# First cross attention of a Flamingo block: weights divided ahead of their transposition, values stationary, copies moved to VectorE

## The chip, the cores and the metric

One Trainium2 chip, all 8 cores. Every core runs the same program on one of eight sequences (data parallel, no exchange between cores). The metric is the device time of the slowest core, in microseconds. All arithmetic but the warm-up matmuls and one mask is float32.

## What is computed

A gated block: cross attention to a context of 77 tokens, six layers of local attention with feed-forward, a second cross attention, and a mixture of eight experts. The change touches the first of these, on one sequence of 128 tokens of width 128, with 16 heads of 64:

```python
x = x + jnp.tanh(g_xattn[0]) * _L0_xattn_ref(_layernorm(x, axis=-1), ctx_512, Wq, Wk, Wv, Wo, bo)

def _L0_xattn_ref(q, kv, Wq, Wk, Wv, Wo, bo):
    qh = (q @ Wq).reshape(B, N, NUM_HEADS, HEAD_DIM).transpose(0, 2, 1, 3)
    kh, vh = ...  # kv @ Wk, kv @ Wv, split the same way
    scores = jnp.einsum('bhnd,bhmd->bhnm', qh, kh) * scale
    attn = jax.nn.softmax(scores, axis=-1)
    out = jnp.einsum('bhnm,bhmd->bhnd', attn, vh)
    return out.transpose(0, 2, 1, 3).reshape(B, N, INNER) @ Wo + bo
```

## The kernel before

The program is written engine by engine: each engine has its own list of steps, and semaphores (`t_sb`, `p_sb`, `o_sb` ...) tie them together. The program is eight blocks: block 0 is the first cross attention, blocks 1 to 6 are the local layers, block 7 (`LAST`) is the second cross attention; the experts follow. In each attention the 16 heads go in `G` = 8 groups of `GH` = 2 heads. A step is a function of a block and a group. For each block a table (`FIRST_PLAN`, `LOCAL_PLAN`, `SECOND_PLAN`) holds a due time for every step and group, and `due` sorts the steps of an engine by it: the numbers fix nothing but the order in which an engine issues its steps. An engine works through its list strictly in that order, so a step that waits holds up all behind it.

A group of block 0 passes through these steps (engine in brackets):

1. `project` (TensorE): the queries of two heads, turned, into PSUM; `copy_qk` (ScalarE) copies them to `queries_t`.
2. `scores` (TensorE, L583), 128 queries by 2 x 77 keys; `minimum` (VectorE, L1129) finds each row's minimum of the negated scores.
3. `exponent` (ScalarE, L878), one instruction for each head, to `probs`.
4. `transpose_probs` (TensorE, L600), two transpositions into the one PSUM bank `PT`; `copy_probs` (ScalarE, L886) to `probs_t`.
5. `weigh_values` (TensorE, L623): `probs_t` is the stationary operand, the values of a head with a column of ones behind them (65 columns) the moving one. The column of ones gives each row's sum of weights. All groups write one PSUM bank (`PV`), so group g waits until group g-1 is divided (`o_sb`).
6. `invert_sums` and `divide_heads` (VectorE, L1139 and L1151): the heads are divided by the sums, to `heads_out`.
7. `transpose_heads` (TensorE, L636); `copy_heads` (ScalarE, L900) to `heads_t`.
8. `output` (TensorE, L657): accumulates the eight groups in bank `Y`. After the last, `gated` (VectorE, L1205) adds the result to the residual, and the norm of the first local layer begins.

Beside these stand `project_keys` (L463) and `project_values` (L538, two instructions of 512 columns) on the context, the key copies, `keep_warm` (L477, matmuls on zeros, two ahead of each of three steps of the last group), and `gates` and `bias`. Every float32 matmul shows as two records in the trace, a transposition as one.

Of the kernel before, what the change touches and what calls it, by code (L numbers as in the profile page):

```python
# [23 lines left out]
ALU = mybir.AluOpType  # L24
# [4 lines left out]
P = 128  # L29
CTX, CD = 77, 64  # L30
H, HD, HC = 16, 64, 8
G, GH = 8, 2
# [23 lines left out]
WARM = {"start": 9, "keys": 8, "queries": 5, "values": 2, "drain": 2, "last_weights": 1, "second_norm": (4, 1, 1, 1),  # L56
# [53 lines left out]
def evenly(first, later):  # L110
# [7 lines left out]
    "project_keys": (6300, 7156),  # L118
    "project_values": (9614, 11509),
    "project": (8400, 10228, 11081, 12000, 13091, 13538, 14672, 15935),  # L120
    "mask": (11294, 12620, 13304, 14457, 14927, 16148, 17379, 18610),
    "scores": (11295, 12621, 13305, 14458, 14928, 16149, 17380, 18611),
    "transpose_probs": (12835, 14244, 15186, 16363, 17594, 18825, 19776, 21073),
    "weigh_values": (13816, 15400, 16631, 17862, 19093, 20324, 21556, 22787),
    "transpose_heads": (15828, 17273, 18290, 19521, 20966, 22154, 23215, 24018),
    "output": (17059, 18397, 20752, 21287, 22261, 23322, 24125, 24713),
    "copy_input": (5123,),
    "copy_keys": (7433, 8289),
    "copy_values": (11187, 12725),
    "copy_qk": (9934, 11679, 11871, 13216, 14126, 15036, 16122, 17836),  # L130
    "exponent": (12221, 13666, 14298, 15384, 16466, 17204, 18395, 19626),
    "copy_probs": (13388, 14758, 15844, 16926, 18116, 19347, 20256, 21554),
    "copy_heads": (16294, 17664, 18855, 20534, 21832, 22527, 23588, 24391),
    "gates": (19026,),
    "copy_odd_keys": (7433, 12096),
    "minimum": (11871, 13197, 13881, 15034, 15504, 16725, 17956, 19187),
    "invert_sums": (14511, 16095, 17326, 18557, 19788, 21019, 22251, 23482),
    "divide_heads": (14724, 16308, 17539, 18770, 20001, 21232, 22464, 23695),
    "bias": (23893,),
# [77 lines left out]
def build(nc, t, out):  # L217
    ctx = ExitStack()
    with ctx:
# [56 lines left out]
        values_a = sb("values_a", [CTX, H, HD + 1])  # L276
# [16 lines left out]
        rsum = sb("rsum", [P, 2, GH])  # L293
        heads_out = sb("heads_out", [P, 2, GD])
# [142 lines left out]
        def _(pe):  # L437
# [148 lines left out]
            def transpose_probs(blk, g):  # L586
# [761 lines left out]
```

## Times and profile before

| | us |
|---|---|
| three runs | 244.04, 244.53, 245.68 |
| median | 244.53 |
| profiled execution | 244.9 |
| its span on the slowest core (core 3) | 243.0 |
| spans of the eight cores | 241.7 to 243.0 |
| busy: TensorE / its weight loads / VectorE / ScalarE / GpSimd | 235.0 / 185.4 / 149.6 / 159.8 / 95.4 |
| first attention, from the first key projection to the gated sum | 7.29 to 27.50 |

The profile is one execution on the slowest core, times in us from the span's start. A busy time of TensorE is not the work it does, since matmuls overlap and their ends are modelled: how long an instruction keeps the engine is better read from where the next one starts. "Idle before" says how long an engine had nothing to do ahead of an instruction and what ended that.

### The profile page before, as it was taken

To read this page: it belongs to the slowest core of one execution; us is meant where nothing else is said; L and a number is where in the kernel's file an instruction comes from. 1 tells how busy PE (TensorE), PEld (TensorE's weight loads), DVE (VectorE), ACT (ScalarE), POOL (GpSimd) and SP (SyncE) were. 2 spreads that over 40 slices of the span, in tenths; PEclk is the share of its full clock that TensorE was granted. 3 is DMA by queue.
4 is the path that set the end of the run, shared out by engine and by line. 5 is a ranking of instruction groups with operands and counts; after the bars stand their busy time and mean duration, and the time that the engine had idled before them with its cause. 6 is when DMAs were issued, how large, how long until landed. Compare 5 with 4: busy or idle time off the path is not lost.

```text
span 243.0 us, 5324 instructions; the slowest of 8 cores (241.7 to 243.0 us)
## 1 busy us (share of the span) xinstructions
PE 235.0 (97%) x1526; PEld 185.4 (76%) x1526; DVE 149.6 (62%) x515; ACT 159.8 (66%) x543; POOL 95.4 (39%) x118
## 2 busy tenths in 40 slices
PE   7999999999999999999999999999999998999996
PEld 2588566988479876899569985798658975959995
DVE  2044479744996469944897459954798453525342
ACT  2197269955999469975899559985699672822210
POOL 4035069500996039800695009910497000000000
PEclk9999999999999999999999999999999999979999
DMA  6999999999243000700016000420000000000000
GB/s 123 245 276 315 298 394 320 321 341 323 96 144 132 0 3 0 257 5 3 3 29 232 0 0 5 166 93 3 0 4 0 3 0 3 3 0 3 0 3 11
DMA packets 5999, 25.25 MB, mean 104 GB/s; under 512 B 828, under 2 KB 2172, under 8 KB 5330
## 3 DMA queue, kind: packets, MB, share of 16 engines
q1 hardware_dynamic: 5458, 24.29, 31.3%
q10 hardware_dynamic: 512, 0.61, 0.8%
q8 instruction: 13, 0.21, 0.4%
q14 instruction: 16, 0.13, 0.2%
HBM read 24.83 MB, written 0.07 MB: 102 GB/s over the span
## 4 chain that ended last, share of the span: by engine, by line
PE 59%; issue 22%; DVE 9%; POOL 7%; ACT 1%; DVEq 0%; POOLq 0%; ACTq 0%
PE ps L583 8%; PE ps L623 7%; PE ps L477 6%; PE ps L757 6%; PE ps L600 4%; PE ps L552 4%; POOL rnorm L982 4%; PE ps L657 4%; PE ps L528 3%; PE ps L767 3%; POOL rot_cos L975 2%; PE ps L720 2%; DVE rot_sin L1094 2%; PE ps L636 2%; DVE turned L1118 2%
## 5 line engine op out<-in xcount | busy, mean ns | idle before, releaser
L982 POOL TENSOR_TENSOR rnorm<-sumsq,minus_half 128x4 f32<-128x4 f32 x48 | 51.1, 1066 | 32.5 <-DVE sumsq L1101 32.1
L878 ACT ACTIVATE probs<-ps,row_min 128x128 f32<-128x128 f32 (+1 forms) x128 | 37.6, 361 | 1.6 <-DVE row_min L1129 1.3
L967 POOL TENSOR_TENSOR rstd<-moments,minus_half 128x1 f32<-128x1 f32 x10 | 5.6, 556 | 76.7 <-DVE moments L1171 49.0
L1129 DVE TENSOR_REDUCE row_min<-ps 128x2 f32<-128x256 f32 (+1 forms) x64 | 25.1, 393 | 16.4 <-PE ps L583 14.8
L583 PE MATMUL ps<-keys_t,queries_t 128*128 128x256 f32 x96 | 31.0, 405 | 0.0
L975 POOL TENSOR_TENSOR rot_cos<-rot_cos,rot_sin 128x256 f32<-128x256 f32 x42 | 30.3, 726 | 0.0
L528 PE MATMUL ps<-wqkv,x_shift_t 128*128 128x256 f32 x96 | 27.2, 386 | 0.2 <-DVE half_gate L1068 0.2
L868 ACT ACTIVATE keys_t<-ps 64x128 f32<-64x128 f32 x96 | 25.8, 269 | 0.6
L886 ACT ACTIVATE probs_t<-ps 128x256 f32<-128x256 f32 (+1 forms) x64 | 23.2, 383 | 3.9 <-PE ps L600 2.6
L623 PE MATMUL ps<-values,probs_t 128*128 128x65 f32 x192 | 25.7, 267 | 0.0
L623 PEld LDWEIGHTS ps<-values,probs_t 128*128 128x128 f32 x192 | 25.2, 191 | 0.6
L600 PE MATMUL ps<-const,probs 128*128 128x128 f32 (+1 forms) x128 | 25.1, 279 | 0.0
L836 ACT ACTIVATE squares<-ps 128x256 f32<-128x256 f32 x48 | 18.4, 384 | 7.6 <-PE ps L528 7.0
L1101 DVE TENSOR_REDUCE sumsq<-squares 128x4 f32<-128x256 f32 x48 | 19.7, 411 | 5.0 <-ACT squares L836 5.0
L1118 DVE SCALAR_TENSOR_TENSOR turned<-rnorm,rot_cos 128x256 f32<-128x256 f32 x48 | 20.3, 423 | 3.3 <-POOL rnorm L982 3.3
L552 PE MATMUL ps<-const,turned 128*128 128x128 f32 x96 | 19.9, 289 | 2.1 <-DVE turned L1118 1.7
L477 PE MATMUL ps<-warm 128*128 128x512 bf16 x55 | 18.4, 448 | 2.0 <-DVE warm L1265 1.2
L528 PEld LDWEIGHTS ps<-wqkv,x_shift_t 128*128 128x128 f32 x96 | 16.3, 190 | 5.0 <-issue 3.2
L1094 DVE TENSOR_TENSOR rot_sin<-ps,sin_tab 128x256 f32<-128x256 f32 x48 | 19.9, 414 | 0.0
L900 ACT ACTIVATE heads_t<-ps 128x128 f32<-128x128 f32 x56 | 14.3, 281 | 8.5 <-PE ps L636 7.8
L657 PE MATMUL ps<-wo_w,heads_t 128*128 128x128 f32 x96 | 19.8, 294 | 0.0
L1081 DVE TENSOR_TENSOR rot_cos<-ps,cos_tab 128x256 f32<-128x256 f32 x48 | 19.4, 415 | 0.0
(166 smaller groups left out, 448.4 us busy)
## 6 DMA issues: line engine op xcount, KB each, us to landing
wqkv<-in_wqkv SPq DMA_DIRECT2D x5, 1536.0 KB, 27.4
wqkv<-in_experts SPq DMA_DIRECT2D x8, 768.0 KB, 5.4
wo_w<-in_wo_w SPq DMA_DIRECT2D x6, 853.0 KB, 18.1
wqkv<-in_wqkv SPq DMA_DIRECT2D x2, 512.0 KB, 13.3
w_full<-in_w_full SPq DMA_DIRECT2D x6, 128.0 KB, 25.8
row<-in_row SPq DMA_DIRECT2D x1, 578.0 KB, 12.0
wkv_a<-in_wkv_a SPq DMA_DIRECT2D x2, 256.0 KB, 5.2
wqo_a<-in_wqo_a ACTq DMA_DIRECT2D x2, 256.0 KB, 8.9
```

The costliest lines, as they stand in the source:

```text
L477: pe.matmul(ps[:, bank, :], warm16[:, 0:P], warm16[:], start=True, stop=True)
L528: pe.matmul(projected(blk, g), x_shift_t[:], wqkv[:, l % SLOTS, 2 * GD * g:2 * GD * (g + 1)], start=True, stop=True).then_inc(qk_ps, 1)
L552: tr = pe.transpose(ps[:, bank(blk, "transpose_qk", g), j * P:j * P + P], turned[:, m % 2, j * P:j * P + P], ident)
L583: pe.matmul(ps[:, bank(blk, "scores", g), 0:GH * keys], left, right, start=not 0 < blk < LAST, stop=True)\
L600: tr = pe.transpose(ps[0:keys, bank(blk, "transpose_probs", g), h * P:h * P + P], probs[:, n % 2, h, 0:keys], ident)
L623: mm = pe.matmul(ps[:, bank(blk, "weigh_values", g), h * width:(h + 1) * width], probs_t[0:keys, n % 2, h, :], source[0:keys, GH * g + h, ...
L657: pe.matmul(ps[:, Y, 0:P], heads_t[:, n % 2, :], right, start=(g == 0), stop=(g == G - 1)).then_inc(y_ps, 1)
L868: copy = act.activation(keys_t[r, n % 2, h, :], ps[r, bank(blk, "transpose_qk", g), P:2 * P], ACT.Copy)
L878: act.activation(probs[:, n % 2, h, 0:keys], found, ACT.Exp, bias=row_min[:, n % 2, h:h + 1], scale=-1.0).then_inc(p_sb, 1)
L975: pool.tensor_tensor(*sum_of(m), ALU.add).then_inc(ad_sb, 1)
L982: pool.tensor_tensor(rnorm[:, m % 2], sumsq[:, m % 2], minus_half[:], ALU.pow).then_inc(rn_sb, 1)
L1118: dve.scalar_tensor_tensor(turned[:, m % 2].rearrange("p (h d) -> p h d", d=HD), rnorm[:, m % 2].unsqueeze(2).to_broadcast([P, 2 * GH, HD] ...
```

## The change

Block 0 alone is rewritten; six lines elsewhere follow from it, and one constant changes in the last block.

- ScalarE's `exponent` also gives each row's sum (`accum_out`, to `totals`). On VectorE, `invert_totals` inverts the two sums of a group and `scale_probs` multiplies the weights of each head by theirs, 128 x 77 in place. The transpositions of the weights wait for that (`o_sb`).
- `weigh_first`: the values (77 x 64) are the stationary operand, the turned weights (77 x 128) the moving one. The two heads of a group land in PSUM partitions 0 to 63 and 64 to 127, already turned. Groups alternate between two banks. The columns of ones, `divide_heads` and `transpose_heads` are gone from block 0.
- `copy_queries` and `copy_turned` (VectorE) take the place of ScalarE's `copy_qk` and `copy_heads`.
- A new `FIRST_PLAN`. Two of the warm-up matmuls ahead of the last group go, since their step is gone.
- In the last block, two warm-up matmuls instead of one stand ahead of the last `weigh_values`.

```diff
-WARM = {..., "drain": 2, "last_weights": 1, ...
+WARM = {..., "drain": 2, "last_weights": 2, ...
...
-    "weigh_values": (13816, 15400, 16631, 17862, 19093, 20324, 21556, 22787),
-    "transpose_heads": (15828, 17273, 18290, 19521, 20966, 22154, 23215, 24018),
+    "weigh_values": (16613, 17547, 18327, 19022, 20947, 22179, 22898, 23592),
...
-                    "weigh_values": (PV, T)[g % 2 if blk else 0], "transpose_heads": T}[name]
+                    "weigh_values": (PV, T)[g % 2], "transpose_heads": T}[name]
...
             def transpose_probs(blk, g):
...
+                if blk == 0:
+                    pe.wait_ge(o_sb, n + 1)
                 for h in range(GH):
-                    pe.wait_ge(p_sb, GH * n + h + 1)
+                    if blk > 0:
+                        pe.wait_ge(p_sb, GH * n + h + 1)
...
+            def weigh_first(g):
+                pe.wait_ge(pt_sb, g + 1)
+                if g == 0:
+                    pe.wait_ge(va_sb, 2)
+                if g >= 2:
+                    pe.wait_ge(ht_sb, g - 1)
+                for h in range(GH):
+                    mm = pe.matmul(ps[HD * h:HD * h + HD, bank(0, "weigh_values", g), 0:P], values_a[:, GH * g + h, :],
+                                   probs_t[0:CTX, g % 2, h, :], start=True, stop=True)
+                mm.then_inc(pv_ps, 1)
...
+                    if blk == 0:
+                        act.activation(probs[:, n % 2, h, 0:keys], found, ACT.Exp, bias=row_min[:, n % 2, h:h + 1],
+                                       scale=-1.0, accum_out=totals[:, n % 2, h:h + 1]).then_inc(p_sb, 1)
+                        continue
...
+            def copy_queries(blk, g):
+                dve.wait_ge(t_ps, g + 1)
+                if g >= 2:
+                    dve.wait_ge(s_ps, g - 1)
+                dve.tensor_scalar(queries_t[:, g % 2, :], ps[:, QK + g % 2, 0:P], -HD ** -0.5, None, ALU.mult).then_inc(t_sb, 1)
+            def invert_totals(blk, g):
+                dve.wait_ge(p_sb, GH * (g + 1))
+                dve.reciprocal(rsum[:, g % 2], totals[:, g % 2]).then_inc(rs_sb, 1)
+            def scale_probs(blk, g):
+                dve.wait_ge(rs_sb, g + 1)
+                for h in range(GH):
+                    scaled = dve.tensor_scalar(probs[:, g % 2, h, 0:CTX], probs[:, g % 2, h, 0:CTX], rsum[:, g % 2, h:h + 1],
+                                               None, ALU.mult)
+                scaled.then_inc(o_sb, 1)
+            def copy_turned(blk, g):
+                dve.wait_ge(pv_ps, g + 1)
+                if g >= 2:
+                    dve.wait_ge(y_ps, g - 1)
+                dve.tensor_copy(heads_t[:, g % 2, :], ps[:, bank(0, "weigh_values", g), 0:P]).then_inc(ht_sb, 1)
```

What the new table does to the order shows in three places. On TensorE, from the end of the key projections on, before (`warm` is the warm-up, L519 the queries, L538 the values, L583 the scores):

```order
L463 MATMUL ps<-ctx_t,wkv_a 128x77 x8
L477 MATMUL ps<-warm 128x512 x5
L519 MATMUL ps<-x_t,wqo_a 128x128
L477 MATMUL ps<-warm 128x512 x2
L538 MATMUL ps<-wkv_a,ctx_t 77x512
L519 MATMUL ps<-x_t,wqo_a 128x128 x2
L583 MATMUL ps<-head_keys_a,queries_t 128x154
```

The same place in the changed kernel:

```order
L463 MATMUL ps<-ctx_t,wkv_a 128x77 x8
L477 MATMUL ps<-warm 128x512 x2
L538 MATMUL ps<-wkv_a,ctx_t 77x512
L477 MATMUL ps<-warm 128x512 x5
L519 MATMUL ps<-x_t,wqo_a 128x128 x2
L583 MATMUL ps<-head_keys_a,queries_t 128x154 x2
L519 MATMUL ps<-x_t,wqo_a 128x128 x2
L538 MATMUL ps<-wkv_a,ctx_t 77x512
```

The first values move ahead of the first queries, the first two scores stand together. At the end of block 0 TensorE has in the changed kernel (L614 is `weigh_first`, L603 the transposition of weights, L669 the output; L482 is filler behind the block):

```order
L614 MATMUL ps<-probs_t,values_a 64x128 x2
L603 MATMUL ps<-const,probs 77x128 x2
L614 MATMUL ps<-probs_t,values_a 64x128 x2
L669 MATMUL ps<-wqo_a,heads_t 128x128
L477 MATMUL ps<-warm 128x512 x2
L614 MATMUL ps<-probs_t,values_a 64x128 x2
L669 MATMUL ps<-wqo_a,heads_t 128x128
L477 MATMUL ps<-warm 128x512 x2
L669 MATMUL ps<-wqo_a,heads_t 128x128
L482 MATMUL ps<-wqo_a 128x512 x2
```

Every weighing stands between instructions of other shapes, and no turning of heads is left. On VectorE, the middle of block 0 before was a minimum, an inversion and a division for each group (L1129, L1139, L1151); in the changed kernel it reads (L1077 inverts sums, L1083 scales weights, L1163 is the minimum, L1073 copies queries, L1091 copies turned heads):

```order
L1077 RECIPROCAL rsum<-totals 128x2
L1083 TENSOR_SCALAR probs<-probs,rsum 128x77 x2
L1163 TENSOR_REDUCE row_min<-ps 128x2
L1077 RECIPROCAL rsum<-totals 128x2
L1091 COPY heads_t<-ps 128x128
L1083 TENSOR_SCALAR probs<-probs,rsum 128x77 x2
L1163 TENSOR_REDUCE row_min<-ps 128x2
L1073 TENSOR_SCALAR queries_t<-ps 128x128
L1091 COPY heads_t<-ps 128x128
```

Two copies and two scalings for each group have joined the inversion and the minimum, and one division has gone.

## Rows read from the trace of the kernel before

**Rows 1.** The profile's page, its first line.

```profile
span 243.0 us, 5324 instructions; the slowest of 8 cores (241.7 to 243.0 us)
```

**Rows 2.** Stretches: from:to, length, busy PE, PEld, DVE, ACT, POOL; clock, DMA share, GB/s.

```profile
16.00:19.00 3.00, 3.00 (x27) 2.94 (x27) 1.88 (x7) 2.98 (x13) 2.96 (x4) 1.00 1.00 301
...
213.00:216.00 3.00, 2.98 (x10) 1.33 (x9) 1.21 (x6) 1.76 (x3) 0.00 (x0) 0.61 0.00 0
216.00:219.00 3.00, 2.98 (x16) 2.18 (x15) 0.66 (x3) 0.00 (x0) 0.55 (x1) 0.82 0.00 0
```

**Rows 3.** Timeline, block 0 and VectorE in layer 1: start, length, instruction [idle before, releaser].

```profile
14.58 0.38 PE L600 MATMUL ps<-const,probs 128*77 128x128 f32 x2
...
20.99 0.63 PE L623 MATMUL ps<-values_a,probs_t 77*128 77x65 f32 x4
...
22.30 0.63 PE L623 MATMUL ps<-values_a,probs_t 77*128 77x65 f32 x4 [0.25 <-DVE heads_out L1151]
...
27.01 0.38 PE L657 MATMUL ps<-wqo_a,heads_t 128*128 128x128 f32 x2
...
27.50 0.35 DVE L1205 SCALAR_TENSOR_TENSOR resid<-ps,tgate,resid_bias 128x128 f32<-128x128 f32 x1 [1.11 <-PE ps L657]
...
35.47 0.75 DVE L1081 TENSOR_TENSOR rot_cos<-ps,cos_tab 128x256 f32<-128x256 f32 x2
```

**Rows 4.** Chain of work, in order: start, time until the next piece, records.

```profile
17.81 0.22 PE ps L519 x2
18.03 0.26 PE ps L583 x2
18.29 0.22 PE ps L600 x2
...
19.87 0.44 PE ps L623 x4
20.31 0.12 PE ps L636
20.42 0.22 PE ps L657 x2
...
212.28 0.23 PE ps L477
212.51 0.44 PE ps L623 x4
```

**Rows 5.** Timeline of TensorE around the first value projection, records apart.

```profile
10.76 0.38 PE L477 MATMUL ps<-warm 128*128 128x512 bf16 x1
11.07 0.65 PE L538 MATMUL ps<-wkv_a,ctx_t 64*77 64x512 f32 x1
...
11.56 0.59 PE L538 MATMUL ps<-wkv_a,ctx_t 64*77 64x512 f32 x1
12.08 0.38 PE L519 MATMUL ps<-x_t,wqo_a 128*128 128x128 f32 x1
```

**Rows 6.** Groups by line, shapes apart: busy us, mean ns, idle before.

```profile
L878 ACT ACTIVATE probs<-ps,row_min 128x77 f32<-128x77 f32 x16 | 4.3, 321 | 0.0
L886 ACT ACTIVATE probs_t<-ps 77x256 f32<-77x256 f32 x8 | 3.0, 378 | 1.3 <-PE ps L600 1.1
L1129 DVE TENSOR_REDUCE row_min<-ps 128x2 f32<-128x154 f32 x8 | 2.6, 319 | 5.9 <-PE ps L583 5.7
L1151 DVE TENSOR_TENSOR heads_out<-ps,rsum 128x128 f32<-128x128 f32 x8 | 2.3, 291 | 0.3
L1139 DVE RECIPROCAL rsum<-ps 128x2 f32<-128x2 f32 x8 | 1.4, 170 | 4.2 <-PE ps L623 4.2
...
L1177 DVE TENSOR_SCALAR centred_t<-ps,small 128x128 f32<-128x128 f32 x6 | 2.1, 350 | 5.1 <-PE ps L707 5.1
L1228 DVE TENSOR_SCALAR pair_w<-pair_w,half_gate 128x1 f32<-128x1 f32 x1 | 0.2, 205 | 0.0
L926 ACT ACTIVATE table_call<-tgate 128x1 f32<-128x1 f32 x6 | 1.2, 203 | 0.1
```

More of the change, by code:

```diff
@@ L54 @@
 KEYS = [CTX] + [P] * DEPTH + [CTX]
-WARM = {"start": 9, "keys": 8, "queries": 5, "values": 2, "drain": 2, "last_weights": 1, "second_norm": (4, 1, 1, 1),
+WARM = {"start": 9, "keys": 8, "queries": 5, "values": 2, "drain": 2, "last_weights": 2, "second_norm": (4, 1, 1, 1),
         "second_queries": 2, "second_scores": 3, "expert_norm": (4, 1, 1, 2)}
@@ L136 @@
[L136 to L139, printed above, removed]
+    "project_keys": (7200, 8056),
+    "project_values": (9300, 13350),
+    "project": (9914, 11767, 12880, 13136, 14417, 15062, 15971, 16185),
+    "mask": (12409, 12623, 14104, 15275, 16398, 17332, 18754, 19878),
+    "scores": (12410, 12624, 14105, 15276, 16399, 17333, 18755, 19879),
@@ new lines @@
+    "transpose_probs": (14848, 15757, 17119, 18113, 19451, 20413, 21722, 22684),
+    "weigh_values": (16613, 17547, 18327, 19022, 20947, 22179, 22898, 23592),
+    "output": (19665, 20199, 20733, 21375, 21965, 23326, 24020, 24610),
+    "copy_input": (5123,),
+    "copy_keys": (8333, 9189),
+    "copy_values": (10873, 14644),
+    "exponent": (13336, 13990, 15607, 16539, 17877, 18872, 20210, 21172),
+    "copy_probs": (15329, 16261, 17599, 18593, 19932, 20893, 22202, 23164),
+    "gates": (17193,),
@@ L140 @@
+    "copy_odd_keys": (8333, 9189),
+    "copy_queries": (12087, 12301, 13467, 13670, 15461, 15852, 18208, 18723),
+    "minimum": (12986, 13242, 14836, 16050, 16989, 17983, 19331, 20455),
+    "invert_totals": (14105, 14759, 16376, 17308, 18646, 19641, 20979, 21941),
+    "scale_probs": (14318, 15061, 16589, 17583, 18921, 19854, 21192, 22154),
+    "copy_turned": (17385, 18406, 20254, 20733, 21642, 22874, 23593, 24287),
+    "bias": (24485,),
 }
@@ L606, in weigh_values @@
                 pe.wait_ge(pt_sb, n + 1)
-                if 0 < blk < LAST:
+                if blk < LAST:
                     bank_read(blk, "weigh_values", g)
-                elif blk == LAST:
+                    if blk == 1 and g == 0:
+                        pe.wait_ge(ones_sb, 2)
+                    pe.wait_ge(v_sb, VB * (blk - 1) + GH * g // VH + 1)
+                else:
                     if g >= 2:
                         pe.wait_ge(o_sb, n - 1)
-                elif n >= 1:
-                    pe.wait_ge(o_sb, n)
-                if blk == 0 and g == 0:
-                    pe.wait_ge(va_sb, 2)
-                    pe.wait_ge(ones_sb, 4)
-                elif 0 < blk < LAST:
-                    pe.wait_ge(v_sb, VB * (blk - 1) + GH * g // VH + 1)
-                elif blk == LAST and g == 0:
-                    pe.wait_ge(vc_sb, 1)
-                source = values_a if blk == 0 else values_c if blk == LAST else values
+                    if g == 0:
+                        pe.wait_ge(vc_sb, 1)
+                source = values_c if blk == LAST else values
                 for h in range(GH):
```

46 lines of the change are left out of this document (14 added, 32 removed).

## The prediction, made before the changed kernel ran

> **What bounds the kernel now.** The span of the slowest core is 243.0 us [rows 1] of an execution of 244.9 us; what lies around the span is 1.9 us. The change sits in the first attention, so I read that stretch before anything else. The table of stretches comes first: from 16 to 19 us TensorE is busy 3.00 of 3.00 us, ScalarE 2.98, VectorE only 1.88, and the clock is at its upper level, 2.4 GHz [rows 2]. The reader should see two full engines and one with a third of its time left. Since a busy TensorE can still be waiting, I then look at the chain of work: there each piece ends where the next begins, and it runs through TensorE almost without a break. That gives what an instruction really keeps the engine: 0.22 us for a query projection (L519), an output (L657) or a pair of turnings (L600), 0.26 for scores (L583), 0.44 for the weighing of two heads (L623), 0.12 for the turning of heads (L636) [rows 4]. The timeline shows what holds the late groups: group 4 is weighed at 20.99, group 5 at 22.30, 1.31 us apart, and the second had to wait for the division of the first, since both write one bank [rows 3]. At the end the last output starts at 27.01 and the gated sum at 27.50 [rows 3]. Nothing behind that sum is waiting for anything but this chain, so what the stage gains by 27.50 us is what the kernel gains.
>
> **The work that goes from TensorE.** Eight turnings of heads at 0.12 us [rows 4] are 0.96 us, and two warm-up matmuls at 0.23 [rows 4] are 0.46: together 1.4 us less. On ScalarE 16 copies go; it is then not the fullest engine unless the row sums are dear (below). On VectorE eight divisions of 0.29 us [rows 6] go.
>
> **The weighing.** Before, four records (two heads, two records each) took 0.44 us though they moved only 65 columns. After, each record moves 128 columns, as an output's do, and two of those take 0.22 [rows 4]: again 0.44. What is new is that each head uses 64 columns of the array, half of it. The trace of before has no such instruction; its nearest one uses half the rows, the value projection L538. There the last warm-up record starts at 10.76 and streams 512 columns in bfloat16, 0.21 us, so it is through at 10.97; L538 starts at 11.07, its second record at 11.56, and the next full-size instruction only at 12.08 [rows 5]. Its columns alone, four times the 0.22 us of 128 columns, are 0.88. From 10.97 to 12.08 are 1.11, so the trip into half the array and back costs 0.23, of which 0.05 lie between its two records and about 0.18 at the two borders. The changed kernel makes that trip eight times, since every weighing stands between instructions of full size. The Trainium skill has this as a rule that speaks against the change: in "TensorEngine Tiling (Array Packing)", Key Properties, changing the tiling mode drains TensorE; the trace agrees with its 0.18 us at the borders of L538. Without that drain the sum below would come out 8 x 0.18 = 1.4 us lower. Against it stands a gain that no row shows: the two heads lie in different halves and may run side by side. The bounds for one weighing, against the 0.44 of before: from 0.18 - 0.22 = -0.04 us (fully side by side) to 0.18 + 3 x 0.05 = +0.33 (nothing side by side, a gap between all four records). I take half of the side by side: 0.18 - 0.11 = +0.07, because the border is seen in a row and the overlap is not. Eight times that is 0.56 us.
>
> **The row sums on ScalarE.** No row shows an exponent that also gives its sum. It costs nothing if the sum comes with the instruction, and at most another exponent of 0.32 us [rows 6]. The nearest row for the writing of one column is the 128 x 1 activation, 0.20 us [rows 6]; the exponents overlap (16 in 4.3 us are 0.27 each, not 0.32 [rows 6]), so part of it should be hidden. I take 0.15 for each, 0.30 for a group.
>
> **VectorE.** Independent neighbours overlap: two of 0.415 us take 0.75 [rows 3], so an instruction keeps the engine its length less 0.08. A copy of 128 columns from PSUM: nearest the division, 0.29, keeps 0.21. A minimum, 0.32, keeps 0.24. An inversion is 0.17 and its scaling must wait for it, with a hand-off of 0.04: 0.21. A scaling of 77 columns with one scalar per row lies between 0.205 (one column) and 0.35 (128 columns from PSUM) [rows 6]; I take 0.26, so a pair keeps 2 x 0.18 = 0.36. From the end of the first scaling to the end of the last the list holds seven inversions and pairs, 7 x 0.57 = 4.0; six minima, 1.4; four query copies, 0.8; five copies of turned heads, 1.05: 7.3 us.
>
> **The sum.** Up to the first turning of weights, TensorE has the same work in another order, with one projection and one scores more ahead: 14.58 [rows 3] + 0.22 + 0.26 = 15.06. The other chain gives the same: the trip for the values now stands ahead of the first projection, which comes at 10.97 - 0.22 + 1.11 = 11.86; through it and its copy (0.38 + 0.29) to 12.5, through scores and minimum (0.45 + 0.32) to 13.3, two exponents with sums 0.53 + 0.30, inversion 0.21, scalings 0.18 + 0.26, and some 0.2 of hand-offs: 15.0. From there VectorE needs its 7.3 us and, following its list, about 1 us of waits: the last weights are scaled at 23.3. TensorE's remaining work from 15.0 is seven turnings 1.54, three projections 0.66, five scores 1.3, eight weighings 3.52, eight outputs 1.76, four warm-ups 0.92: 9.7 us, and the 0.56 for the trips. Following both lists step by step with these prices TensorE stands idle some 1.0 us: 0.3 ahead of the second turning, the rest in pieces of 0.1 to 0.2 ahead of scores 4 and 5 and turnings 3, 6 and 7, always for VectorE's scaling or ScalarE's exponent. The last output is then issued by 15.0 + 9.7 + 0.56 + 1.0 = 26.3; the gated sum starts 0.49 after the start of that output [rows 3], 0.27 after its issue is over: 26.5, against 27.50. That is 1.0 us gained, less than the 1.4 taken from TensorE, since VectorE's list is now as long as TensorE's.
>
> **The one warm-up more at the end.** In the last block a warm-up of 0.23 us stands at 212.28 directly ahead of the last weighing, with no gap behind it [rows 4]; a second one delays what follows by about 0.2 us. It could earn something: on this core the clock falls to a mean of 0.61 and 0.82 in the two stretches after it [rows 2], so in part of them the engine ran at 1.2 GHz, while the cores of this execution spread from 241.7 to 243.0 [rows 1]. If the dip goes, up to 0.5 us come back. I count the delay, +0.2, and keep the other for the range.
>
> Net: -1.0 + 0.2 = -0.8 us. Against the profiled execution, 244.9 - 0.8 = 244.1; that execution is 0.4 above the median of the three runs, so for the median 244.53 - 0.8 = **243.7 us**.
>
> **The rivals.**
> - *Half the array is dear (slower).* The weighing is serial and has its gaps: +0.33 instead of +0.07 for each, 8 x 0.26 = 2.1 us later, of which some 0.3 are covered by the waits: the gated sum at 28.3, 0.8 late, and 244.53 + 0.8 + 0.2 = 245.5. For it: the row of L538. Against it: L538 has nothing to put side by side. It decides from about +0.2 us for each weighing on, where 8 x 0.13 eat the 1.0.
> - *ScalarE becomes the bound.* If a sum costs 0.32, the eight pairs of exponents take 8 x 2 x 0.17 = 2.7 us more on an engine that in the hand-followed list has 1 us to spare: about 1.7 late, 244.53 + 0.9 = 245.4. Against it: the 0.20 us row is for a whole instruction.
> - *Side by side, and cheap scaling.* Weighing -0.04 each (0.9 us better than assumed) and scalings of 0.205 (14 x 0.055 = 0.8 us off VectorE's list): both lists shrink alike, so about 0.8 more: 242.9; with the dip gone at the end, 242.3. The Trainium skill, "TensorE: Matmul & The Clock Gate", Part 3, lets matmuls into different column groups run concurrently; no run here shows it yet.
> - *The clock falls in the first attention.* TensorE now waits a little more often. At the dip's shares, 3 x 0.39 + 3 x 0.18 = 1.7 us of TensorE's time would be lost in a stage that it fills: 245.4. Against it: TensorE still has about 9 of each 10 us filled.
> - *Nothing changes:* the trips cost just what the turnings saved (+0.18 each, fully serial): the sum at 27.4, and 244.6.
>
> **How the numbers follow.** Forecast, -0.2 to -1.6 us: 0.50. Half the array dear: 0.13. Nothing changes: 0.12. ScalarE: 0.05. Side by side and cheap: 0.14. Clock: 0.06. The range runs from 242.3 (the good case with the dip gone) to 245.2 (most of the dear cases) and leaves out about 2 in 10. A measurement of this kernel can tell about 1% from no change, 2.4 us: that would be below 242.1 or above 247.0. Faster than that needs the good case and more, 0.09 with what I may have missed; slower needs two dear cases together, 0.06; within it 0.85.
>
> **What the profile would show.** The distance from a weighing's start to the next instruction's: 0.5 us if I am right, 0.4 if side by side, over 0.6 if dear. The start of the first turning of weights: 15.0. A group's exponents with sums: 0.83 us. A scaling: 0.26. VectorE nearly full from 15 to 23 us. The gated sum at 26.5 instead of 27.50, and everything behind it earlier by the same 1.0 until 212 us. I would be wrong if the turnings of weights came more than 1.3 us apart, if the clock fell below its upper level between 12 and 28 us, or if the layers behind did not move along.

## The result and the profile after

| | before | after |
|---|---|---|
| runs beside each other, us | 244.04, 244.53, 245.68, 246.01 | 247.79, 248.53, 249.06, 251.44 |
| median | 245.1 | 248.8 |
| ratio, 95% interval | | 1.0161 [1.0119, 1.0202] |
| profiled execution / its span | 244.9 / 243.0 | 247.79 / 246.0 |
| first key projection to gated sum, slowest core | 7.29 to 27.50 | 7.84 to 31.05 |

The change makes the kernel 1.6% slower; 243.7 us had been predicted, with nothing above 245.2 in the range. Some runs below were on chips where one die ran every kernel, the kernel before too, about 2 us slower at a mean clock of 0.988, in the traces lower only from 225 us on; there the ratio counts, and the lengths of stages. "The stage" is from here on the first attention, from the start of the first key projection (L463) to the start of VectorE's gated sum (L1205 before, L1240 after). In the kernel before it takes 20.2 us on each of the eight cores.

The first line of the page after, and its busy times:

```profile
span 246.0 us, 5314 instructions; the slowest of 8 cores (243.7 to 246.0 us)
PE 234.9 (96%) x1517; PEld 182.8 (74%) x1517; DVE 156.1 (63%) x539; ACT 158.2 (64%) x543; POOL 95.4 (39%) x117
```

TensorE's busy time has not moved (235.0 before), so its total explains nothing. The stretches of the first attention do (same columns as [rows 2], core 5):

```profile
18.00:21.00 3.00, 2.20 (x19) 1.42 (x17) 2.96 (x9) 2.06 (x11) 3.00 (x4) 1.00 1.04 334
21.00:24.00 3.00, 2.53 (x15) 1.59 (x16) 2.36 (x12) 0.98 (x5) 0.26 (x1) 0.74 1.03 263
24.00:27.00 3.00, 3.00 (x19) 2.71 (x19) 1.70 (x7) 2.03 (x10) 0.00 (x0) 0.69 1.03 290
...
213.00:216.00 3.00, 3.00 (x29) 2.93 (x28) 1.84 (x11) 2.49 (x10) 0.00 (x0) 1.00 0.03 5
216.00:219.00 3.00, 2.98 (x20) 1.76 (x20) 0.78 (x6) 1.28 (x3) 0.00 (x0) 1.00 0.00 0
```

From 18 to 21 us VectorE is full (2.96 of 3.00), TensorE is not (2.20), and GpSimd is busy all the time. From 21 to 27 the clock is at 0.74 and 0.69, so partly at 1.2 GHz. At the end it stays up where it fell before (0.61 and 0.82 in [rows 2]). VectorE's timeline there, and GpSimd's:

```profile
15.05 0.43 DVE L1083 TENSOR_SCALAR probs<-probs,rsum 128x77 f32<-128x77 f32 x2
...
16.16 1.35 DVE L1083 TENSOR_SCALAR probs<-probs,rsum 128x77 f32<-128x77 f32 x2
17.43 0.47 DVE L1073 TENSOR_SCALAR queries_t<-ps 128x128 f32<-128x128 f32 x2
17.82 0.30 DVE L1163 TENSOR_REDUCE row_min<-ps 128x2 f32<-128x154 f32 x1
18.05 0.15 DVE L1077 RECIPROCAL rsum<-totals 128x2 f32<-128x2 f32 x1
18.24 1.18 DVE L1083 TENSOR_SCALAR probs<-probs,rsum 128x77 f32<-128x77 f32 x2
...
19.82 1.50 DVE L1083 TENSOR_SCALAR probs<-probs,rsum 128x77 f32<-128x77 f32 x2
...
22.13 0.42 DVE L1083 TENSOR_SCALAR probs<-probs,rsum 128x77 f32<-128x77 f32 x2
```

```profile
15.49 1.00 POOL L1010 TENSOR_TENSOR cos_tab<-row,const 128x384 f32<-128x384 f32 x1 [10.28 <-DMA const<-in_const]
16.45 1.95 POOL L1015 TENSOR_TENSOR sin_tab<-row,const 128x384 f32<-128x384 f32 x2
18.36 0.99 POOL L1010 TENSOR_TENSOR cos_tab<-row,const 128x384 f32<-128x384 f32 x1
19.31 1.95 POOL L1015 TENSOR_TENSOR sin_tab<-row,const 128x384 f32<-128x384 f32 x2
```

A pair of scalings takes 0.42 us while GpSimd is idle and 1.18 to 1.50 us while it builds its tables of cosines and sines: some 2.7 us more over groups 1 to 3. The held pairs end at 17.51, 19.42 and 21.32, each some 0.06 behind the end of a table (17.44, 19.35, 21.26). Copies and minima between them, which read PSUM, keep their 0.27 and 0.30; the inversions, two columns from SBUF to SBUF, keep 0.15. The DMA queues are no explanation: their share is 1.03 from 21 to 27 us too, where the pairs are back at 0.42. TensorE waits for the late weights ahead of three turnings, and it is after these waits that the clock falls on cores 1, 5 and 7. The other five cores wait as long (2.0 to 2.5 us in all behind the first turning) and keep the upper level; why, no run shows. On core 5:

```profile
17.65 0.41 PE L603 MATMUL ps<-const,probs 128*77 128x128 f32 x2 [0.84 <-DVE probs L1083]
19.56 0.42 PE L603 MATMUL ps<-const,probs 128*77 128x128 f32 x2 [0.41 <-DVE probs L1083]
21.47 0.41 PE L603 MATMUL ps<-const,probs 128*77 128x128 f32 x2 [0.86 <-DVE probs L1083]
```

The stage takes 23.0 to 23.2 us on these three cores and 21.5 to 22.1 on the other five. The gated sums of the two cross attentions, before (core 3) and after (core 5), divide the rest:

```profile
215.04 0.35 DVE L1205 SCALAR_TENSOR_TENSOR resid<-ps,tgate,resid_bias 128x128 f32<-128x128 f32 x1 [1.67 <-PE ps L644]
```

```profile
31.05 0.35 DVE L1240 SCALAR_TENSOR_TENSOR resid<-ps,tgate,resid_bias 128x128 f32<-128x128 f32 x1 [0.58 <-PE ps L669]
...
218.94 0.35 DVE L1240 SCALAR_TENSOR_TENSOR resid<-ps,tgate,resid_bias 128x128 f32<-128x128 f32 x1 [1.28 <-PE ps L656]
```

The 3.0 us between the spans are +0.55 ahead of the stage (the start of the key projections varies from 6.9 to 8.0 between the cores of either kernel), +3.00 in the stage, +0.35 from one gated sum to the other (187.54 to 187.89) and -0.90 behind the last (27.96 to 27.06), where the clock no longer falls. The +0.35 are two things: some +0.6 in the six layers (experiment 9) and -0.27 in the second cross attention, from its norm's `rstd` to the next (15.28 to 15.01), where the clock no longer falls either. The layers' code is not touched by the change, so their +0.6 wants an explanation of its own.

### The profile page after: what moved, and what is told of

It is laid out like the page before. It is cut to its first block, busy times and chain, and to the rows that moved or that the text cites. A ratio compares the mean times of both kernels' runs of the same rounds, so it can differ in the third digit from the quotient of the medians.

```text
span 246.0 us, 5314 instructions; the slowest of 8 cores (243.7 to 246.0 us)
## 1 busy us (share of the span) xinstructions
PE 234.9 (96%) x1517; PEld 182.8 (74%) x1517; DVE 156.1 (63%) x539; ACT 158.2 (64%) x543; POOL 95.4 (39%) x117
## 4 chain that ended last, share of the span: by engine, by line
PE 40%; issue 33%; POOL 12%; DVE 10%; DMA 3%; ACT 0%; DVEq 0%; ACTq 0%; POOLq 0%
POOL rnorm L993 6%; PE ps L583 6%; PE ps L768 6%; POOL rot_cos L986 4%; PE ps L552 3%; PE ps L477 3%; PE ps L778 3%; PE ps L528 3%; PE ps L603 3%; PE ps L637 3%; DMA ctx_t<-in_ctx_t 3%; DVE turned L1152 2%; PE ps L669 2%; DVE rot_sin L1128 2%; DVE row_min L1163 2%
## 5 line engine op out<-in xcount | busy, mean ns | idle before, releaser
L889 ACT ACTIVATE probs<-ps,row_min 128x128 f32<-128x128 f32 (+1 forms) x112 | 33.4, 367 | 1.5 <-DVE row_min L1163 1.3
L1163 DVE TENSOR_REDUCE row_min<-ps 128x2 f32<-128x256 f32 (+1 forms) x64 | 25.0, 392 | 11.6 <-PE ps L583 10.3
L583 PE MATMUL ps<-keys_t,queries_t 128*128 128x256 f32 x96 | 31.0, 405 | 0.0
L603 PE MATMUL ps<-const,probs 128*128 128x128 f32 (+1 forms) x128 | 25.7, 284 | 2.2 <-DVE probs L1083 2.1
L552 PE MATMUL ps<-const,turned 128*128 128x128 f32 x96 | 19.9, 289 | 2.0 <-DVE turned L1152 1.7
L669 PE MATMUL ps<-wo_w,heads_t 128*128 128x128 f32 x96 | 19.8, 293 | 0.1
L1128 DVE TENSOR_TENSOR rot_sin<-ps,sin_tab 128x256 f32<-128x256 f32 x48 | 19.9, 414 | 0.0
L603 PEld LDWEIGHTS ps<-const,probs 128*128 128x128 f32 (+1 forms) x128 | 16.3, 148 | 4.7 <-issue 2.0
L583 PEld LDWEIGHTS ps<-keys_t,queries_t 128*128 128x128 f32 x96 | 14.4, 189 | 6.6 <-ACT keys_t L875 6.2
```

The source lines that it names most:

```text
L552: tr = pe.transpose(ps[:, bank(blk, "transpose_qk", g), j * P:j * P + P], turned[:, m % 2, j * P:j * P + P], ident)
L583: pe.matmul(ps[:, bank(blk, "scores", g), 0:GH * keys], left, right, start=not 0 < blk < LAST, stop=True)\
L603: tr = pe.transpose(ps[0:keys, bank(blk, "transpose_probs", g), h * P:h * P + P], probs[:, n % 2, h, 0:keys], ident)
L889: act.activation(probs[:, n % 2, h, 0:keys], found, ACT.Exp, bias=row_min[:, n % 2, h:h + 1], scale=-1.0).then_inc(p_sb, 1)
L1128: dve.tensor_tensor(out, halves, table, ALU.mult).then_inc(sn_sb, 1)
L1163: dve.tensor_reduce(row_min[:, n % 2], found, AX.X, ALU.min).then_inc(mn_sb, 1)
```

## The experiments

**Theory.** A VectorE scaling from SBUF to SBUF stands still while a GpSimd table instruction runs; the late weights make TensorE wait; on some cores the clock then falls. **Rivals:** the weighing in half arrays or the new order keeps TensorE; the row sums keep ScalarE; the clock alone is the cause.

**1. Tables late.** All tables wait until the weights are scaled.

```diff
             base = rot_base.rearrange("p (k a d) -> p k a d", k=2, a=2)
             half = HD // 2
+            pool.wait_ge(o_sb, G)
```

> GpSimd builds its tables (six instructions of 1.0 us) only after all weights are scaled, VectorE's list is unchanged. Theory (a scaling from SBUF to SBUF stands still while a GpSimd table instruction runs): every pair of scalings takes 0.43 us, in groups 1 to 3 as well (1.18 to 1.50 before), the length from the first key projection to the gated sum is 19.2 to 20.0 us on all cores (changed kernel 21.7 to 23.2, kernel before 20.2), the clock stays at its upper level, the time is 244 to 245.5 us, the tables now being late for the first norm by up to 0.5 us. Rival 1 (the two half-array weighings and the order on TensorE are too dear): the length stays at 21.7 or more. Rival 2 (the row sums on ScalarE): the same, and the scalings wait for their sums.

Measured: ratio 1.0051 [1.0032, 1.0070], the clock at its upper level in the stage on all cores, and the stage 19.56 or 19.57 us on every one of the eight. VectorE and GpSimd on core 0:

```profile
15.97 0.42 DVE L1084 TENSOR_SCALAR probs<-probs,rsum 128x77 f32<-128x77 f32 x2
...
17.39 0.43 DVE L1084 TENSOR_SCALAR probs<-probs,rsum 128x77 f32<-128x77 f32 x2
...
27.93 0.20 DVE L1045 BATCH_NORM_AGGREGATE moments<-stats 128x2 f32<-128x9 f32 x1
27.94 1.94 POOL L1016 TENSOR_TENSOR sin_tab<-row,const 128x384 f32<-128x384 f32 x2
29.84 0.57 POOL L978 TENSOR_TENSOR rstd<-moments,minus_half 128x1 f32<-128x1 f32 x1
```

Without tables beside it the stage is 0.64 us shorter than before the change, not 1.3 to 3.0 longer. The rivals on TensorE and ScalarE are out. The version is still slower than the kernel before: the norm's `rstd` now queues on GpSimd behind the tables until 29.84, 1.7 us after its moments are there, and the longer layers of experiment 9 have stayed. By the ratio, taken on the 244.53 us of the forecasts, the time is 245.8 us, just above the 244 to 245.5 expected; the delay of the norm had been put at up to 0.5 us.

**2. One multiplication of two tensors,** GpSimd unchanged.

```diff
-                for h in range(GH):
-                    scaled = dve.tensor_scalar(probs[:, g % 2, h, 0:CTX], ..., rsum[:, g % 2, h:h + 1], None, ALU.mult)
-                scaled.then_inc(o_sb, 1)
+                weights = probs[:, g % 2, :, 0:CTX]
+                dve.tensor_tensor(weights, weights, rsum[:, g % 2].unsqueeze(2).to_broadcast([P, GH, CTX]), ALU.mult).then_inc(o_sb, 1)
```

> The two scalings of a group (one scalar per row) become one multiplication of two tensors, the second being the inverted sums spread over the columns; GpSimd works beside it as in the changed kernel. Theory (only VectorE's form that reads and writes SBUF with one tensor input is held up; operations with two tensor inputs from SBUF were not lengthened beside a busy GpSimd, 415 to 426 ns): one instruction of 0.3 to 0.4 us in all groups, length of the stage 19.2 to 20.0 us, clock at its upper level, 243 to 244.5 us. Rival (anything of VectorE that reads and writes SBUF stands still beside GpSimd's tables): multiplications of 1.0 us in groups 1 to 3, length 21 to 22 us. Rival (TensorE or ScalarE sets the pace): length 21.7 or more with cheap multiplications.

Measured: 0.9974 [0.9959, 0.9989], stage 19.9 to 20.7 us, clock up on all cores. Core 3:

```profile
15.86 0.31 DVE L1083 TENSOR_TENSOR probs<-probs,rsum 128x154 f32<-128x154 f32 x1
17.28 1.05 DVE L1083 TENSOR_TENSOR probs<-probs,rsum 128x154 f32<-128x154 f32 x1
...
18.74 0.62 DVE L1083 TENSOR_TENSOR probs<-probs,rsum 128x154 f32<-128x154 f32 x1
...
20.23 1.12 DVE L1083 TENSOR_TENSOR probs<-probs,rsum 128x154 f32<-128x154 f32 x1
```

By the ratio the time, 243.9 us, came as forecast, for a wrong reason: the form with two tensors is held too (1.05 and 1.12 against 0.31), and on most cores the stage missed its 19.2 to 20.0. My theory that only the form with one tensor input is held falls. This version gains on the changed kernel: a group has one instruction to be held, not two, the stage grows by only 0.3 to 1.1 us over the 19.57, and the clock stays up. What it gains on the kernel before is not the stage, which took 20.2 there; the second warm-up at the end (experiment 10) accounts for about as much.

**3. From PSUM.** The exponents stay in their scores' bank, and the multiplication reads them there.

```diff
-                        act.activation(probs[:, n % 2, h, 0:keys], found, ACT.Exp, ...
+                        act.activation(found, found, ACT.Exp, ...
...
+                weights = ps[:, bank(0, "scores", g), 0:GH * CTX].rearrange("p (h k) -> p h k", h=GH)
```

> The exponents stay in their scores' PSUM bank, and VectorE's multiplication reads them from there and writes the weights to SBUF; GpSimd's tables stand where the changed kernel has them. The next scores for that bank now wait for the multiplication. Theory (held is what reads both tensors from SBUF beside GpSimd's tables, not what reads PSUM): multiplications of 0.3 to 0.35 us in all groups although GpSimd is busy from 15.5 to 21.3 us, length of the stage 19.6 to 20.6 us (the scores' new wait costs something), time 244 to 245.5 us. Rival (any VectorE instruction that writes much to SBUF is held): 1.0 us in groups 1 to 3.

Measured: 1.0036 [1.0020, 1.0052]. On core 0 GpSimd's tables run from 15.17 to 20.9:

```profile
15.43 0.31 DVE L1087 TENSOR_TENSOR probs<-ps,rsum 128x154 f32<-128x154 f32 x1
...
17.08 0.32 DVE L1087 TENSOR_TENSOR probs<-ps,rsum 128x154 f32<-128x154 f32 x1
...
18.62 0.31 DVE L1087 TENSOR_TENSOR probs<-ps,rsum 128x154 f32<-128x154 f32 x1
```

All eight groups take 0.31 or 0.32 on all eight cores, those beside busy tables too. The same operation on the same shapes is held when its large input is in SBUF and not held when it is in PSUM: that settles what is held. The stage missed my range (21.2 against 19.6 to 20.6): the scores' new wait for the multiplication costs more than I had allowed (on core 0 TensorE idles 0.7 us ahead of three scores; the rest is not divided).

The Trainium skill, "SBUF — State Buffer", Who interferes with whom, says that VectorE and GpSimd share a pair of ports to SBUF that one of them holds for a whole instruction; that VectorE needs it in its faster modes, which a scaling from SBUF to SBUF can enter, and, beside a GpSimd instruction that reads SBUF, for two inputs from SBUF; and that the one that issues second blocks. The trace agrees: up to 1.035 us for a single scaling, 1.05 for the two-tensor form, 0.31 for that from PSUM, and ends that coincide with GpSimd's.

**4. Tables twice.** GpSimd builds its tables two times over, so it is busy until about 27 us (27.11 on core 1).

> GpSimd builds the tables twice, so it is busy from 15.5 to 27 us and not to 21.3. Theory: the scalings of groups 4 to 6, 0.42 us a pair in the changed kernel, now take 1.0 to 1.5 us as those of groups 1 to 3 do, the stage is 2 to 3.5 us longer (24 to 26.5 us), the time 250 to 253 us. Rival (the long scalings of groups 1 to 3 have to do with their place in the list, not with GpSimd): groups 4 to 6 stay at 0.42 and the time at 248 to 249 us.

Measured: 1.0257 [1.0216, 1.0297], stage 23.9 to 27.6 us. Core 1, VectorE and then the stretches:

```profile
22.14 1.22 DVE L1086 TENSOR_SCALAR probs<-probs,rsum 128x77 f32<-128x77 f32 x2
23.70 1.57 DVE L1086 TENSOR_SCALAR probs<-probs,rsum 128x77 f32<-128x77 f32 x2
25.99 1.18 DVE L1086 TENSOR_SCALAR probs<-probs,rsum 128x77 f32<-128x77 f32 x2
27.59 0.43 DVE L1086 TENSOR_SCALAR probs<-probs,rsum 128x77 f32<-128x77 f32 x2
```

```profile
24.00:27.00 3.00, 2.71 (x14) 1.97 (x13) 2.96 (x8) 1.81 (x9) 3.00 (x4) 0.54 1.00 277
27.00:30.00 3.00, 3.00 (x16) 2.06 (x16) 1.26 (x6) 0.62 (x3) 0.11 (x1) 0.50 0.97 340
```

Twice the cause, about twice the effect: 4.3 to 8.1 us over the 19.57, against 2.0 to 3.6 in the changed kernel (up to 26.5 had been expected for the stage). On core 1 groups 4 to 6 are held and group 7, behind the tables, is not; the clock falls on all eight cores.

**5. The waits filled.** Warm-up matmuls (3, 1, 3) stand ahead of the turnings of groups 1, 2 and 3.

```diff
+                    if blk == 0 and name == "transpose_probs":
+                        for _ in range((0, 3, 1, 3, 0, 0, 0, 0)[g]):
+                            pe.matmul(ps[:, Y, :], warm16[:, 0:P], warm16[:], start=True, stop=True)
```

> Changed kernel with 3, 1 and 3 warm-up matmuls ahead of the turnings of the weights of groups 1, 2 and 3, where TensorE waited 0.84, 0.41 and 0.86 us. Theory (the held scalings cost 1.5 to 1.8 us of the stage, the fall of the clock on cores 1, 5 and 7 that they bring costs 1.3 to 1.5 us more): the clock is 1.00 in the first attention on all cores, the length of the stage 21.5 to 22.2 us on all, the scalings of groups 1 to 3 still 1.2 to 1.5 us, the time 246.3 to 247.5 us. Rival (the clock alone is the cause): 244.5 us. Rival (the clock costs nothing here): 248 to 249 us.

Measured: 1.0094 [1.0063, 1.0125] against the change's 1.0161; the clock is 1.00 in the stage on all cores, the stage 21.5 to 22.9 us, and the pairs are still held (1.2 to 2.0). The upper end of my range was passed a little, as on core 6 the tables met groups 0 to 2. So the fallen clock is about 0.7% of the change's 1.6% (an estimate: the intervals of the two ratios just overlap), and it goes when TensorE is kept busy; about 0.9% stay with the clock up, the hold (and experiment 9).

**6. Both heads in the same half,** on the version of experiment 7: both heads go to partitions 0 to 63, side by side in the bank's columns, and two copies bring them into place.

```diff
-                    mm = pe.matmul(ps[HD * h:HD * h + HD, bank(0, "weigh_values", g), 0:P], values_a[:, GH * g + h, :],
+                    mm = pe.matmul(ps[0:HD, bank(0, "weigh_values", g), h * P:h * P + P], values_a[:, GH * g + h, :],
```

> As the version with the split tables, but both heads of a weighing are written to the same 64 partitions, side by side in the bank's columns, so that they can't lie in different column halves of the array; two copies instead of one bring them to their places. Theory (in different halves the two heads run side by side): the weighing takes 0.6 to 0.75 us from its start to the next instruction's instead of 0.46, the stage is 0.8 to 2 us longer. Rival (they never ran side by side): the weighing stays at 0.46, and only the second copy, 0.2 us a group on VectorE, is paid: up to 0.5 us.

Measured: 1.0106 [1.0060, 1.0152]; the stage is 21.92 us on all cores against 19.59 in experiment 7. TensorE on core 0, first with different halves (experiment 7), then with the same one:

```profile
16.91 0.44 PE L614 MATMUL ps<-probs_t,values_a 77*64 77x128 f32 x4
17.29 0.44 PE L603 MATMUL ps<-const,probs 128*77 128x128 f32 x2
```

```profile
17.36 0.65 PE L614 MATMUL ps<-probs_t,values_a 77*64 77x128 f32 x4
17.95 0.44 PE L603 MATMUL ps<-const,probs 128*77 128x128 f32 x2
```

From a weighing's start to the next instruction's are 0.38 us with different halves and 0.59 with the same. Ahead of it the last record of 128 columns keeps TensorE 0.20 instead of 0.11, a gap of 0.09 either way, so I count 0.47 and 0.68 for the trip. Two heads in different column halves do run side by side, and this is worth 0.21 us each time, 1.7 us in eight. The stage grew by 2.33, more than the 0.8 to 2 expected; the remaining 0.6 fit the eight second copies, which no run takes by themselves.

**7. Tables split.** One multiplication as in experiment 2; the first layer's tables (a sixth) wait until all weights are scaled, the other five layers' until the first layer's attention.

```diff
+            pool.wait_ge(o_sb, G)
+            tables(slice(0, 1))
             norm_scale(LN_L)
...
+                if blk == 1:
+                    tables(slice(1, DEPTH))
```

> Two things together: the scaling of a group is one multiplication of two tensors (0.32 us), and GpSimd's tables are cut by layers: those of the first layer are built once all weights are scaled (a sixth of the work, about 1.5 us), those of the other five at the end of the first layer's attention, where GpSimd waited 10 us for the next norm. Theory (the tables' presence beside the scalings is all that made the change slow): no multiplication over 0.35 us, length from the first key projection to the gated sum 19.2 to 19.6 us on all cores (kernel before 20.2, late tables 19.57), the norm's 1/deviation comes at once after its moments (it was 1.7 us late with all tables late), the time 0.3 to 0.6% under the kernel before. Rival (the tables cost as much wherever they stand): within 0.2% of the kernel before or slower.

> The version with one multiplication a group and the split tables once more, on another chip and beside the three runs below (in its first run the cores 4 to 7 were 2 us slower than 0 to 3, as in every kernel run with it). Theory: stage 19.6 us on all cores against 20.2 of the kernel before, and the second warm-up at the end takes the clock's fall there away: 0.3 to 0.6% under the kernel before on all cores. Rival: what the stage gains is lost behind it, within 0.2%.

Measured: 0.9973 [0.9954, 0.9992], and on the other chip 0.9996 [0.9982, 1.0010]. The stage is 19.58 to 19.60 us on all cores both times, no multiplication takes over 0.32, and `rstd` is not late. But the first layer, from `rstd` to `rstd`, takes 26.5 us instead of 25.9: what the stage gains is lost there. Beside it ran a control, the kernel before with the split tables:

> Control: the kernel before with the split tables alone. Its first attention has no VectorE instruction that reads its large operand from SBUF beside GpSimd's tables, so the theory expects the stage at 20.2 us as before and the time within 0.2% of the kernel before. Rival (the tables disturb every kernel here, and the gain of the split version has nothing to do with the change): 0.3% faster or more.

Measured: 1.0045 [1.0027, 1.0063], a miss: not neutral but slower. On four cores the stage is its 20.2, on the other four 21.1 to 21.9 (on three of them TensorE waited 0.61 to 0.65 us for the transfer of its query weights, as in the first line below; on core 6 the clock fell between 9 and 15 us, all ahead of the tables; why the transfer was late there is not shown, so the 0.45% is not the tables' price alone). On all eight the first layer takes 26.5 us, and the trace of core 0 says why:

```profile
10.38 0.49 PE L519 MATMUL ps<-x_t,wqo_a 128*128 128x128 f32 x2 [0.65 <-DMA wqo_a<-in_wqo_a]
...
45.77 0.86 POOL L1003 TENSOR_TENSOR cos_tab<-row,const 128x320 f32<-128x320 f32 x1
45.88 1.02 DVE L1126 SCALAR_TENSOR_TENSOR turned<-rnorm,rot_cos 128x256 f32<-128x256 f32 x1 [0.53 <-POOL rnorm L982]
```

The layer's last turned group is made from SBUF and takes 1.02 instead of 0.43: the hold has only moved.

**8. Tables split, later.** The rest waits until that group is turned.

```diff
                 if blk == 1:
+                    pool.wait_ge(un_sb, G)
                     tables(slice(1, DEPTH))
```

> The split version, with the tables of the other five layers only after the last group of the first layer is turned, and without VectorE's wait for them ahead of the second layer (the norm between them orders it). In the first split version VectorE's last turned group read SBUF beside the tables and took 1.02 us instead of 0.43, and the layer from norm to norm 26.52 us instead of 25.91. Theory (that hold is what the split gave back): the layer takes 25.9 to 26.0, all that the first attention gains (19.6 against 20.2 us) stays, the time is 0.3 to 0.6% under the kernel before. Rival (the split costs 0.6 us wherever the rest stands): 26.5, within 0.2%.

Measured: 0.9960 [0.9942, 0.9977], the first layer 25.9 us, the stage 19.6 on all cores. This beats both kernels, by 0.4% and about 2%. Not all of the 0.4% is the stage: the second warm-up alone gives the kernel before 0.2% (experiment 10).

**9. The longer layers.** From `rstd` to `rstd`, the second layer takes 28.80 us in the changed kernel and 28.55 before, the fourth 28.50 and 28.16, on every core. Experiments 1, 4 and 5 had the long ones, experiment 2 the short ones; it has eight VectorE instructions fewer, 531 instead of 539. Experiment 6, back at 539 by its second copies, had both (28.85 and 28.51, against 28.60 and 28.16 in experiment 7). Experiment 3, with 531 and more waits in that list, had only the second of the two. In the second layer of the changed kernel (core 0) VectorE stops between two instructions that usually follow at 0.2 us:

```profile
81.51 0.17 DVE L1173 RECIPROCAL rsum<-ps 128x2 f32<-128x2 f32 x1
...
81.96 0.29 DVE L1185 TENSOR_TENSOR heads_out<-ps,rsum 128x128 f32<-128x128 f32 x1 [0.28 <-DVE rsum L1173]
```

So I added eight memsets of one column to experiment 2, at the very start.

> The version with one multiplication a group, and eight memsets of one column on VectorE at the very start, where it waits for its input: VectorE's list is as long as the changed kernel's again. Theory (VectorE stops for 0.25 and 0.34 us at fixed places of its own list, wherever the kernel stands by then): the second and the fourth layer behind the first attention take 28.80 and 28.50 us from norm to norm, as in the changed kernel, and not 28.55 and 28.16 as in the kernel before and in the version with one multiplication; the first attention is not longer. Rival (the longer layers are an after-effect of the first attention, the held scalings or the fallen clock): 28.55 and 28.16.

Measured: 28.80 and 28.50 on the eight cores (247.3 us beside 247.1 of the kernel before), and the same stop at the same place:

```profile
79.88 0.17 DVE L1172 RECIPROCAL rsum<-ps 128x2 f32<-128x2 f32 x1
80.33 0.29 DVE L1184 TENSOR_TENSOR heads_out<-ps,rsum 128x128 f32<-128x128 f32 x1 [0.28 <-DVE rsum L1172]
```

In the fourth layer the stop is ahead of `ffn_t<-centred_t,ps`, at 113.00, 0.48 us instead of 0.13. So it is how much stands ahead in VectorE's list, not what it is, that decides where VectorE stops. What it waits for there no run shows.

**10. The second warm-up at the end,** alone in the kernel before, and taken back out of experiment 7; experiment 2 once more beside the latter.

> Kernel before with one edit of the change alone: two warm-up matmuls ahead of the last weighing instead of one. Theory A (the second warm-up keeps the clock from falling in the last block, where it fell on four cores of the kernel before): clock 1.00 in 210 to 222 us on all cores, the time 0.1 to 0.3% lower. Theory B (the clock there depends on when the block is reached): the fall still shows on some cores, and the time is 0 to 0.2 us higher.

> The split version with one warm-up matmul ahead of the last weighing, as the kernel before has it. Theory A (the second warm-up keeps the clock up in the last block): the clock falls to its lower level between 210 and 222 us on some cores, 0.2 to 0.5 us slower than the split version. Theory B (whether it falls is not the warm-up's doing): no difference, or 0.2 us faster.

> One multiplication a group, tables where the changed kernel has them: stage 19.9 to 20.7 us depending on where the tables fall on each core, 0.2 to 0.3% under the kernel before, 0.5 to 1 us slower than the split version.

Measured: the kernel before with two warm-ups 0.9980 [0.9960, 1.0000], clock 1.00 from 210 to 222 us on all cores. Experiment 7 with one: 1.0009 [0.9987, 1.0032] beside 0.9996 with two, and the clock falls on six cores between 210 and 219 us. From the last block's `rstd` to the one behind it are 15.01 us with two, in every run; with one, 14.89 where the clock stays up and 15.3 to 15.6 where it falls. So up to that norm the warm-up costs 0.12 us and saves 0.3 to 0.6 on a core whose clock would fall. Behind the norm such a core loses more: in the kernel before 26.5 to 27.0 us to the end on the four cores whose clock fell, 26.0 or 26.1 on the others. Together that is 1.0 to 1.2 us on such a core. The intervals of the ratios overlap; the rows settle it: with one warm-up the clock fell between 210 and 219 us on 12 of the 24 cores of three runs, with two on none of 104 in thirteen. Experiment 2 again: 0.9987 [0.9969, 1.0005] beside 0.9996 of experiment 7. I had expected the split to win by 0.5 to 1 us, and it did not, for the reason of the control.

## Why the prediction was wrong

The step that failed is the price of VectorE's list, "a scaling of 77 columns ... I take 0.26, so a pair keeps 2 x 0.18 = 0.36", bounded by 0.205 and 0.35. The number itself was right, the neighbour was missed: beside GpSimd's tables a pair takes 1.18 to 1.50 us on core 5, and up to 1.91 on others. All instructions of that line in the changed kernel (ns, least/median/most):

```profile
L1083 DVE TENSOR_SCALAR probs<-probs,rsum x16: 246/261/1035, 15.1 to 27.5; 128x77 f32<-128x77 f32 x16
```

The median is 0.261, the longest 1.035. Both bounds came from rows without GpSimd at work beside them, though [rows 2] shows GpSimd busy 2.96 of 3 us in just that stretch. The trace of the kernel before even had a sign, alike on all eight cores: the first norm's scaling, SBUF to SBUF, takes 0.45 us at 4.66, beside a GpSimd memset that ends 0.12 us later, and the same line 0.35 at 29.10 with GpSimd idle. In the changed kernel, which has one memset fewer there, it takes 0.40.

```profile
4.66 0.45 DVE L1036 TENSOR_SCALAR normed<-resid,moments,rstd 128x128 f32<-128x128 f32 x1 [0.74 <-POOL rstd L967]
4.66 0.12 POOL L991 MEMSET values_c<- 77x16 f32 x1
...
29.10 0.35 DVE L1036 TENSOR_SCALAR local<-resid,moments,rstd 128x128 f32<-128x128 f32 x1 [0.69 <-POOL rstd L967]
```

Point by point, by the steps of the prediction:

- *TensorE's work, the weighing +0.07:* the trip is 0.46 to 0.47 against 0.44, so +0.02 to +0.03; the side by side of which I took half comes nearly whole, and the rival "half the array is dear" is out. The rule of the Trainium skill that stood beside the good case ("TensorE: Matmul & The Clock Gate", Part 3, column groups run concurrently) has its row now: 0.38 against 0.59 in experiment 6.
- *Row sums +0.15 an exponent:* a sum is an instruction of its own of 0.20 us, half hidden. A group takes 0.71 us, from 16.64 to 17.35 in the lines below (ScalarE, core 5), where two exponents took 0.54: +0.09 each. ScalarE did not become the bound.

```profile
16.64 0.31 ACT L886 ACTIVATE probs<-ps,row_min 128x77 f32<-128x77 f32 x1
...
17.15 0.20 ACT L886 ACTIVATION_READ_ACCUMULATOR probs<-ps,row_min 128x1 f32 x1
```

- *First turning of weights and the sum:* without the tables (experiment 1, core 3) the turning starts 8.11 us after the first key projection; forecast were 7.7 (15.0 less 7.29). From there to the gated sum are 11.46, forecast 11.5. The stage comes out at 19.57 against 19.21: the whole hand-made sum was 0.36 off. That the 11.5 came out so well is in part luck: the weighings were 8 x 0.04 = 0.3 us cheaper than priced, so other terms were dearer by about as much, and no run says which.
- *VectorE's list with the tables:* +2.0 to +2.5 us of stage on the cores with a full clock (21.5 to 22.1 against 19.57), on none of my lists. This alone turns the -0.64 us of experiment 1 into a loss of 1.3 to 1.9.
- *The rival "the clock falls in the first attention",* chance 0.06: it happened, on cores 1, 5 and 7, at 0.9 to 1.7 us (23.0 to 23.2 against 21.5 to 22.1), close to the 1.7 I had priced. What I had against it, "TensorE still has about 9 of each 10 us filled", fell with the step before.
- *The warm-up at the end, +0.2, with the dip's 0.5 kept for the range:* +0.12 and, where the clock would fall, 1.0 to 1.2 us back up to the end of the program (experiment 10). I counted the wrong one of the two, and put the other at half its size.
- *"Everything behind it earlier by the same 1.0 until 212 us":* missed by the two stops of VectorE, 0.24 and 0.34 us, which the longer list of block 0 brings with it.
- *The signs of being wrong:* all three came. The turnings were up to 2.85 us apart (core 6), the clock fell between 21 and 27 us, and the layers did not move along. The first sign was set too low: the turnings were up to 1.55 apart before the change and 1.57 in experiment 1.

## What to carry to other kernels

Price a new instruction by rows with the same neighbours: look up what the engine that shares its memory path does in that very stretch, and ask whether the large operands lie in SBUF. An engine far off the critical path, as GpSimd here, can hold another for a whole instruction, though not with every instruction: in the six layers VectorE's `turned` group, two inputs from SBUF, keeps 0.41 to 0.43 us beside GpSimd's `rnorm` of four columns (1.07 us), and the sums `sumsq`, one input from SBUF, keep 0.41 beside its `rot_cos` of 256. So move its long instructions to where VectorE reads PSUM, and check each place where they land (experiments 7 and 8). Work that moves between engines has a second price where TensorE's clock hangs on its waits; a filled wait is cheaper than a lost clock.

## What the runs showed of the hardware that was not expected

- A VectorE multiplication of 128 x 154 takes 0.31 us with its large input in PSUM or with GpSimd idle, and up to 1.16 with it in SBUF beside GpSimd's tables (experiment 2 and its repetition). The hold works the other way too: beside experiment 2's multiplications single tables took 1.07 to 1.16 instead of 1.00.
- Two weighings into different column halves keep TensorE 0.38 us, into the same half 0.59.
- VectorE stops for 0.24 and 0.34 us at places that eight harmless instructions at the start of the program bring about, near 80 and 113 us. GpSimd has such a stop: 0.25 us in the sixth layer of experiment 8 (28.33 against 28.16), and in the other changed kernels whose table list is twice as long.
